# A neighbour search that reads PSUM directly, and a new order of the opening, in a two-layer graph kernel

**Trace summary.** How to read it: one execution, slowest core, us unless ns; L and a number is a source line. 1 busy time by engine, 2 the same in 40 slices (tenths; PEclk the granted TensorE clock), 3 DMA queues, 4 the chain that set the end, 5 groups by cost and what they waited for, 6 DMA issues and landing times.

```text
span 442.0 us, 7913 instructions
## 1 busy us (share of the span) xinstructions
PE 427.5 (97%) x2022; PEld 342.2 (77%) x2022; DVE 407.8 (92%) x690; ACT 351.7 (80%) x689; POOL 192.2 (43%) x582
## 2 busy tenths in 40 slices
PE   6798999999999999999999999999999999999996
PEld 6386778688787878878787887878788787878884
DVE  6989999999999999999999999999999999878454
ACT  3699978879798897979799797969979796994550
POOL 1243453625545452544554353464445346443112
PEclk9599999999999999999999999999999999999999
DMA  8910025264372627245270725427162632212225
GB/s 318 411 62 2 1 92 195 96 212 170 122 260 95 199 88 285 95 172 208 95 270 28 271 95 205 175 96 283 42 246 92 234 147 96 96 76 116 96 95 195
DMA packets 18346, 67.75 MB, mean 153 GB/s; under 512 B 1424, under 2 KB 1808, under 8 KB 18320
## 3 DMA queue, kind: packets, MB, share of 16 engines
q1 hardware_dynamic: 18320, 67.44, 41.5%
HBM read 33.88 MB, written 33.55 MB: 153 GB/s over the span
## 4 chain that ended last, share of the span: by engine, by line
PE 80%; DVE 9%; DMA 4%; issue 4%; ACT 2%; POOL 0%; DVEq 0%; POOLq 0%; SPq 0%; ACTq 0%
PE ps_main L1032 68%; PE ps_fv L1126 9%; DVE stats L721 3%; PE ps_top L1103 3%; DMA x_sb<-x_in 2%; DMA out<-x_sb 1%; DVE h_lo L809 1%; ACT h_f L413 1%; DVE lo_sum L828 1%; ACT h_hi L423 1%; PE ps_main L1043 1%; PE ps_fv L1032 1%; DVE found L698 1%; DVE sim_rest L687 1%; DVE top L693 1%
## 5 line engine op out<-in xcount | busy, mean ns | idle before, releaser
L472 ACT ACTIVATE r_f<-ps_main,relu_bias 128x1024 f32<-128x1024 f32 x64 | 71.3, 1114 | 51.3 <-PE ps_main L1032 46.1
L573 POOL TENSOR_TENSOR h_lo<-h_f,h_hi 128x1024 fp32r<-128x1024 f32 x30 | 76.6, 2553 | 63.4 <-ACT h_hi L423 63.2
L797 DVE SCALAR_TENSOR_TENSOR x_sb<-ps_main,bias,x_sb 128x1024 f32<-128x1024 f32 x62 | 78.9, 1274 | 7.5 <-PE ps_main L1032 6.1
L413 ACT ACTIVATE h_f<-x_sb,neg_mr,rstd 128x1024 f32<-128x1024 f32 x64 | 78.9, 1235 | 8.2 <-DVE neg_mr L740 8.2
L817 DVE SCALAR_TENSOR_TENSOR r_lo<-r_f,r,r_hi 128x1024 fp32r<-128x1024 f32 x64 | 81.9, 1279 | 0.5 <-ACT r_hi L482 0.3
L721 DVE BATCH_NORM_STATS2 stats<-x_sb 128x6 f32<-128x512 f32 x128 | 79.0, 676 | 2.8 <-DMA x_sb<-x_in 2.8
L1032 PE MATMUL ps_main<-h_hi,w_lo 128*128 128x512 f32 x256 | 80.4, 395 | 0.7 <-DVE x_sb L797 0.7
L1032 PE MATMUL ps_main<-h_hi,w_hi 128*128 128x512 f32 x256 | 79.2, 391 | 0.0
L600 POOL TENSOR_TENSOR cols<-h_hi,h_lo 128x2 f32 x256 | 41.3, 203 | 83.2 <-issue 48.5
L1032 PE MATMUL ps_main<-r_hi,w_lo 128*128 128x512 f32 x248 | 76.9, 391 | 0.0
L1032 PE MATMUL ps_main<-r_hi,w_hi 128*128 128x512 f32 x248 | 76.5, 390 | 0.0
(11 more groups left out here) (79 smaller groups left out, 492.6 us busy)
## 6 DMA issues: line engine op xcount, KB each, us to landing
x_sb<-x_in SPq DMA_DIRECT2D x30, 1024.0 KB, 5.1
out<-x_sb SPq DMA_DIRECT2D x30, 1024.0 KB, 4.3
x_sb<-x_in SPq DMA_DIRECT2D x4, 512.0 KB, 4.8
out<-x_sb SPq DMA_DIRECT2D x3, 512.0 KB, 2.7
out<-x_sb SPq DMA_DIRECT2D x2, 256.0 KB, 3.1
w_t<-w_t_in SPq DMA_DIRECT2D x1, 256.0 KB, 8.2
ident<-ident_in SPq DMA_DIRECT2D x1, 64.0 KB, 16.9
bias<-b_in SPq DMA_DIRECT2D x2, 1.0 KB, 7.8
```

Of the source, the lines that this page charges most:

```text
L413: nc.scalar.activation(h_f[:, bb % HS, c], x_sb[:, bb % XS, c], ACT.Relu, bias=neg_mr[:, g, e, c:c + 1], scale=rstd[:, g, e, c:c + 1], acc ...
L472: nc.scalar.activation(r_f[:, e, m], ps_main[:, m * N:(m + 1) * N], ACT.Relu, bias=relu_bias[:, g, m, e:e + 1], scale=1.0 / DEG ** 2, accu ...
L573: nc.gpsimd.tensor_tensor(h_lo[:, bb % HS, c], h_f[:, bb % HS, c], h_hi[:, bb % HS, c].bitcast(F32), ALU.subtract).then_inc(q["h_lo_pool"], 1)
L797: nc.vector.scalar_tensor_tensor(out=part, in0=half, scalar=bias2[:, m:m + 1], in1=part, op0=ALU.add, op1=ALU.add).then_inc(q["out_done"], 1)
```

**Starting point.**

| | before |
|---|---|
| median of 3 runs | 444.16 us (443.65 to 444.4) |
| the profiled execution's own time | 443.83 us |
| its span in the trace | 442.0 us |
| TensorE matmul busy | 427.5 us (97%) |
| VectorE busy | 407.8 us (92%) |
| ScalarE busy | 351.7 us (80%) |
| Pool busy | 192.2 us (43%) |
| mean granted TensorE clock | 0.988 |

**Task.**

```python
def _construct_adj(x, k):                    # k = 8
    fv = x.mean(axis=1)                      # one mean row of 1024 per batch
    nf = fv / norm(fv)
    sim = nf[:, :, None] * nf[:, None, :]
    _, idx = top_k(sim, k + 1)
    idx = idx[..., 1:]                       # eight neighbours, without the first
    adj = zeros.at[b, r, idx].set(1.0)
    adj = maximum(adj, swapaxes(adj, 1, 2)); diagonal = 1
    return adj

def _gc(x, adj, W, b):
    deg = adj.sum(axis=2, keepdims=True)
    return einsum('bij,bjh->bih', adj / deg, x @ W.T + b)

h = maximum(layernorm(x, axis=-1), 0.0)
g = _construct_adj(h, 8)
r = relu(_gc(swapaxes(h, 1, 2), g, adj, b1))
x = x + swapaxes(_gc(r, g, adj, b2), 1, 2)
```

**Modification.** ScalarE's copy of `ps_fv` to `sim` goes; VectorE's first maximum and its replacement, and ScalarE's sign count, read `ps_fv`. The sign count moves behind the replacement, and TensorE waits for the count in place of the copy. In the opening, TensorE gets 46 and 14 more matmuls without use, the first low part goes from VectorE to Pool, and the row sums of batches 0 and 3 are made in two parts. The lists of steps of ScalarE, VectorE and Pool get a new order, in the opening and in the pair.

```diff
-            def copy_sums(s, off):
-                    act.wait_ge(q["fv_ready"], s.pair(off, plus=1))
...
-                    nc.scalar.activation(sim[0:2, 0:N], ps_fv[0:2, :], ACT.Copy).then_inc(q["fv_copied"], 1)
             def count_positive(s, off):
-                    act.wait_ge(q["fv_copied"], s.pair(off, plus=1))
-                    nc.scalar.activation(sign_of[0:2, :], sim[0:2, 0:N], ACT.Sign,
+                    act.wait_ge(q["top_steps"], s.pair(off, 5, 3))
+                    if s.has(off - 4, B):
+                        act.wait_ge(q["flags_ready"], s.pair(off - 4, plus=1))
+                    nc.scalar.activation(sign_of[0:2, :], ps_fv[0:2, :], ACT.Sign,
                                          accum_out=signs[0:2, g:g + 1]).then_inc(q["signed"], 1)
 # ScalarE, pair
                 norm_h(s, 3, 0)
-                norm_h(s, 3, 1)
                 high_h(s, 3, 0)
                 relu_half(s, 0, 0)
+                norm_h(s, 3, 1)
                 high_h(s, 3, 1)
                 small_r8(s, 0)
                 relu_half(s, 0, 1)
-                count_positive(s, 0)
                 high_r(s, 0, 0)
                 relu_tops(s, 0)
-                copy_sums(s, 2)
+                high_r(s, 0, 1)
                 relu_tops(s, 1)
-                high_r(s, 0, 1)
+                count_positive(s, 2)
+                norm_h(s, 4, 0)
                 relu_half(s, 1, 0)
-                norm_h(s, 4, 0)
+                norm_h(s, 4, 1)
                 high_r(s, 1, 0)
                 relu_half(s, 1, 1)
-                norm_h(s, 4, 1)
+                high_h(s, 4, 0)
                 fix_cols(s, 0)
                 fix_cols(s, 1)
-                high_h(s, 4, 0)
+                high_r(s, 1, 1)
                 high_h(s, 4, 1)
-                high_r(s, 1, 1)
 # Pool, opening
+                first_low(0, 0)
 # VectorE, the search
-                    nc.vector.max(top1[0:2], sim[0:2, 0:N]).then_inc(q["top_steps"], 1)
+                    nc.vector.max(top1[0:2], ps_fv[0:2, :]).then_inc(q["top_steps"], 1)
-                    nc.vector.match_replace(out=sim_rest[0:2], in_to_replace=drop1[0:2], in_values=sim[0:2],
+                    nc.vector.match_replace(out=sim_rest[0:2, 0:N], in_to_replace=drop1[0:2], in_values=ps_fv[0:2, :],
 # VectorE, opening (two = batches 0 to 6)
                 bn(two, 4, 1)
+                sum_top(two, 0)
+                bn(two, 5, 0)
+                small_vectors(two, 0)
+                low_h(two, 3, 0)
                 bn_end(two, 4)
-                sum_top(two, 0)
-                low_h(two, 3, 0)
-                small_vectors(two, 0)
-                bn(two, 5, 0)
                 bn(two, 5, 1)
-                bn(two, 6, 0)
+                low_r(two, 0, 0)
                 bn_end(two, 5)
-                low_r(two, 0, 0)
+                fix(two, 0)
                 top_first(two, 2)
...
                 out_half(two, 0, 0)
+                bn(two, 6, 0)
 # VectorE, pair: the list after the change
+                low_r(s, -1, 1)
+                out_half(s, -2, 1)
+                sum_top(s, 0)
                 bn(s, 4, 1)
+                small_vectors(s, 0)
+                copy_delta(s, 0)
                 bn_end(s, 4)
+                least_flag(s)
                 low_h(s, 2, 1)
                 low_h(s, 3, 0)
                 sum_low(s, 2)
                 bn(s, 5, 0)
                 bn(s, 5, 1)
                 sum_low(s, 3)
                 out_half(s, -1, 0)
+                top_first(s, 2)
+                bn_end(s, 5)
+                top_drop(s, 2)
+                variance(s, 4)
+                top_rest(s, 2)
+                out_half(s, -1, 1)
+                shift(s, 4)
+                top_next(s, 2)
+                top_find(s, 2)
                 low_r(s, 0, 0)
+                top_clamp(s, 2)
+                low_r(s, 0, 1)
+                low_r(s, 1, 0)
                 fix(s, 0)
                 fix(s, 1)
+                last_delta(s)
                 out_first(s)
                 bn(s, 6, 0)
 # TensorE, row sums and opening
-                    pe.wait_ge(q["fv_copied"], s.pair(off - 2, plus=1))
+                    pe.wait_ge(q["signed"], s.pair(off - 2, plus=1))
...
                 keep_busy(90)
-                sums(one, 2)
+                pe.wait_ge(q["h_made"], 1)
+                keep_busy(46)
+                sums(one, 2, [0])
+                keep_busy(14)
+                sums(one, 2, [1])
                 sums(one, 3)
                 keep_busy(60)
...
                 top_product(two, 0)
-                sums(two, 3)
+                sums(two, 3, [0])
                 first_product(two, 1, 0)
+                sums(two, 3, [1])
                 first_product(two, 1, 1)
```

More of the change, by code:

```diff
@@ L172, in gnn_kernel @@
         names = """bn_done aggr_done first_eps first_pow first_ready eps_ready pow_ready coef_ready h_made h_hi_ready
-        h_lo_vec h_lo_pool lo_summed fv_ready fv_copied signed
+        h_lo_vec h_lo_pool lo_summed fv_ready signed
         top_steps idx_ready gathered top_summed top_ready bias_ready r8_ready rest_ready delta_ready
@@ L384, in _ @@
         def _(act):
-            def copy_sums(s, off):
-                if s.has(off, B):
-                    act.wait_ge(q["fv_ready"], s.pair(off, plus=1))
-                    if s.has(off - 2, B):
-                        act.wait_ge(q["signed"], s.pair(off - 2, plus=1))
-                    nc.scalar.activation(sim[0:2, 0:N], ps_fv[0:2, :], ACT.Copy).then_inc(q["fv_copied"], 1)
             def count_positive(s, off):
@@ L512, in opening @@
                 norm_h(one, 2, 0)
+                norm_h(one, 2, 1)
                 high_h(one, 2, 0)
-                norm_h(one, 2, 1)
                 norm_h(one, 3, 0)
@@ L517, in opening @@
                 norm_h(one, 3, 1)
-                high_h(one, 3, 1)
                 act.wait_ge(consts_loaded, 48)
                 nc.scalar.activation(w_hi[:], w_t[:], ACT.Copy).then_inc(w_ready, 1)
-                copy_sums(one, 2)
+                high_h(one, 3, 1)
                 norm_h(two, 2, 0)
@@ L524, in opening @@
                 norm_h(two, 2, 1)
+                count_positive(one, 2)
                 high_h(two, 2, 1)
-                count_positive(two, 0)
                 norm_h(two, 3, 0)
@@ L530, in opening @@
                 high_h(two, 3, 1)
+                relu_half(two, 0, 0)
                 act.wait_ge(consts_done, 5)
                 small_r8(two, 0)
-                relu_half(two, 0, 0)
+                high_r(two, 0, 0)
                 relu_tops(two, 0)
-                high_r(two, 0, 0)
-                copy_sums(two, 2)
                 relu_half(two, 0, 1)
                 relu_tops(two, 1)
+                relu_half(two, 1, 0)
                 high_r(two, 0, 1)
-                relu_half(two, 1, 0)
                 high_r(two, 1, 0)
                 relu_half(two, 1, 1)
+                count_positive(two, 2)
                 norm_h(two, 4, 0)
+                fix_cols(two, 0)
+                fix_cols(two, 1)
+                norm_h(two, 4, 1)
                 high_r(two, 1, 1)
-                norm_h(two, 4, 1)
                 high_h(two, 4, 0)
                 high_h(two, 4, 1)
-                fix_cols(two, 0)
-                fix_cols(two, 1)
             opening()
@@ L581, in first_power, with first_low @@
                                         ).then_inc(q["first_pow"], 1)
+            def first_low(b, c):
+                pool.wait_ge(q["h_hi_ready"], C * b + c + 1)
+                nc.gpsimd.tensor_tensor(h_lo[:, b, c], h_f[:, b, c], h_hi[:, b, c].bitcast(F32), ALU.subtract
+                                        ).then_inc(q["h_lo_pool"], 1)
             def power(s, off):
@@ L653, in opening @@
                 low_h(two, 3, 1)
+                power(two, 4)
                 keep_flag(two, 0)
-                power(two, 4)
                 gather(two, 2)
@@ L675, in top_first @@
                 if s.has(off, B):
-                    hold("fv_copied", s.pair(off, plus=1))
-                    nc.vector.max(top1[0:2], sim[0:2, 0:N]).then_inc(q["top_steps"], 1)
+                    hold("fv_ready", s.pair(off, plus=1))
+                    nc.vector.max(top1[0:2], ps_fv[0:2, :]).then_inc(q["top_steps"], 1)
             def top_drop(s, off):
@@ L908, in first_low @@
                 dve.wait_ge(q["h_hi_ready"], C * b + c + 1)
+                if c == b % 2:
+                    dve.wait_ge(q["h_lo_pool"], b)
                 nc.vector.tensor_tensor(h_lo[:, b, c], h_f[:, b, c], h_hi[:, b, c].bitcast(F32), ALU.subtract
@@ L922, in opening @@
                 first_variance(1)
-                first_low(0, 0)
+                first_shift(1)
                 first_high(0, 1)
-                first_shift(1)
                 bn(one, 4, 0)
+                bn(one, 4, 1)
                 bias_parts()
                 first_low(0, 1)
-                bn(one, 4, 1)
+                bn_end(one, 4)
```

(53 more changed lines are left out.)

**Predicted.** TensorE was taken to bound the kernel nearly everywhere, VectorE close behind; the copy's removal gave nothing and the opening 1.0 us, so 444.16 - 1.0 = 443.2 us, range 441.8 to 444.6 us.

**Outcome.** The kernel now needs 8.5% more time.

The changed kernel takes 480.51 us (median of 4 runs, 480.1 to 485.58) against 443.9 us for the kernel before on the same chip (443.38 to 444.4). The ratio is 1.0847, with a 95% interval of 1.0796 to 1.0897: 8.5% slower.

The account below looks back on a forecast made before the run.

Parts of the forecast that it names:

- the new orders keep a packed TensorE stream packed: Pairs: the packed TensorE stream was to keep the opening's 1.0 us to the end, 444.16 to 443.2 us.
- the gain of the opening: Opening: sums and filler matmuls about 1.3 us sooner, update moved by 0.6 to 1.9 us, taken as 1.0 us.
- a tail of 0.15 us a pair: Pairs: TensorE waits for VectorE about 0.15 us in each of 15; 445.5 us; slower had chance 0.15 overall.
- TensorE is the bound with VectorE close behind: From 60 to 200 us: TensorE busy 139.63 of 140 us, VectorE 137.31.
- the removed copy gives nothing by itself: 16 pairs: taking out ScalarE's 1.01 us copy gains nothing alone, as ScalarE has some 22 us free there.
- the 0.5 us of slack a pair: Pairs: VectorE was taken to have about 0.5 us of slack, against 0.1 us more for reading PSUM.
- reading PSUM costs VectorE 0.1 us a pair: Pairs: maximum and replacement from PSUM take 0.05 us more each, estimated from 1.27 against 1.22 us.
- the opening brings the first output update 0.6 to 1.9 us forward: Opening: VectorE's first output update, before at 48.56 us, moves by 0.6 to 1.9 us; 1.0 us taken.
- The search, said to start up to 1 us sooner: Opening: VectorE's search starts up to 1 us sooner, as the 0.97 us wait for the copy goes.
- the added matmuls without use let the row sums run at the high clock: Opening: extra matmuls fill part of a 4.16 us gap; first row sums at 0.49 us a matmul, against 0.27 later.
- The way to a slower time that the prediction named: Pairs: new orders make TensorE wait for VectorE about 0.15 us in each of 15, adding 1.3 us: 445.5 us.

**Why the prediction was wrong.**

**The main cause of the 36.6 us.** In the changed kernel VectorE's low part of the relu stands at the head of its list for a pair, where Pool's full-tile low part of `h` starts 0.1 to 0.8 us before it, in 13 pairs. Both read two tiles in SBUF, and VectorE's instruction does not proceed until Pool's is finished: it takes 2.7 to 3.4 us in place of 1.27 us, and all steps of its kind together 21.1 us longer. Behind it in the new list stands the sum of the gathered columns, on which TensorE waits: TensorE stood 1.8 us for it in most of these pairs, and a pair took 27.6 us in place of 25.5. Of the 36.3 us by which the span of the trace grew, 27.3 us are these 2.1 us in 13 pairs, 8.1 us are pairs in which TensorE's clock fell after such a gap, and 1.9 us lie ahead of the pairs (one slow pair of the kernel before takes 1.0 us off). With nothing altered but a wait that holds Pool's operation back until VectorE's step is done, the kernel took 448.6 us instead of 480.5 us. This agrees with the Trainium skill, "SBUF — State Buffer", section "Who interferes with whom": a VectorE instruction with two SBUF inputs contends with a GpSimd instruction that reads SBUF, the pair of ports that the two engines share is an exclusive lock, and the order of issue decides who blocks. A further kernel, with the low part moved behind the aggregate of batch 4's statistics (478.8 us), showed the symmetry: with Pool 0.06 us ahead VectorE's sum took 3.43 us in place of 1.22, with VectorE 0.03 us ahead Pool's operation took 3.46 us in place of 2.41.

**That the new orders keep a packed TensorE stream packed.** This is the step that failed. The prediction carried the gain of the opening unchanged through 15 pairs; it let the new order of the lists in the pair count for nothing in its sum, apart from a tail of 0.15 us a pair. It took the steps' durations as the trace had them, but the duration of such a step depends on what Pool does at that moment: in place of nothing, the pairs cost 34.4 us. The trace before already showed it: a low part of the relu with 1.87 us and one of Pool's low parts with 3.07 us, both overlapping an operation of the other engine, in the timelines of 50 to 60 us, against 1.27 and 2.41 us undisturbed. Half of Pool's low parts were longer than they need be: 15 of 30 took 2.5 to 3.3 us.

**That TensorE is the bound with VectorE close behind, and the removed copy gives nothing by itself.** Right for the kernel before, and no run speaks against the second half: ScalarE's busy time fell by 11 us and no gain showed, though no run took the copy out alone. With Pool held back, TensorE was busy 139.64 of 140 us again. But the 0.5 us of slack a pair, a mean of VectorE's busy time, is not that of the way to the gathered sum: in that kernel the weight load of the small product stood 13 times for this sum.

**That reading PSUM costs VectorE 0.1 us a pair, 0.05 us for each of two steps.** Right for one of the two and harmless: as medians of 16, the maximum took 1.21 us from PSUM and 1.16 us from SBUF, the replacement 1.20 us from either. The 1.22 us from which the prediction estimated is the maximum in the opening, not that of most pairs.

**That the opening brings the first output update 0.6 to 1.9 us forward, 1.0 us in the end.** Wrong in sign. The update started at 49.65 us in place of 48.56 us, and the first product of batch 2 at 50.97 us in place of 49.88 us. The search, said to start up to 1 us sooner as it no longer waits for the copy, started at 24.02 us in place of 23.09 us. The two steps that the change set beside Pool's operations stood still for 2.2 us (a cast of 2.88 us instead of 0.69) and 1.4 us (a low part of 2.63 us instead of 1.21). Taking both meetings away, on top of Pool's wait, made the median 1.0 us less (447.59 against 448.6 us, with intervals that overlap) and left the product at 51.22 us. That the added matmuls without use let the row sums run at the high clock held only for the first four, 1.13 us in place of 1.97: behind the next gap TensorE ran at the lower clock again. With the meetings away that gap was 3.10 us and the next twelve row sums took 1.9 us for four. With a gap of 3.08 us in a kernel with the same steps up to there (the first low part back on VectorE, the relu's low part behind the aggregate) four of them still ran in 1.10 us, and the product started at 50.27 us. So the meetings and the clock both count in the opening. How much each costs rests on one trace of each kernel.

**The way to a slower time that the prediction named,** TensorE waiting for VectorE in each pair, is what happened, but at 1.8 us and not 0.15 us a wait. On top came TensorE's clock: after four of these gaps the granted clock fell to 0.50, and the pair took 28.8 us (where it was low for about 3 us, twice) or 30.4 us (for over 6 us, twice), 8.1 us in all. Whether a gap of this length brings the clock down was not steady: gaps of 1.76 to 1.92 us elsewhere did not.

**What stays open.** With the meetings gone, the kernel is still 3.8 us slower than before the change. About 2.5 us lie in the pairs (25.8 us against 25.5 us), the rest ahead of them. The trace points to VectorE's order for the pairs: TensorE's weight load for the small product waits 12 times for the gathered sum, which stands behind the relu's low part and an output update. No run moved the sum forward, and none took the new orders of ScalarE and of VectorE apart.

**What to carry to other kernels.**

Before a VectorE instruction with two SBUF operands is moved, lay Pool's timeline beside VectorE's: durations are only fixed as long as the two do not meet, and two lists that repeat can meet in every round, as here in 13 pairs. Steps that read PSUM, and statistics with one input, kept their durations here under a long Pool operation and are what to put there; where the lists cannot be arranged so, a wait on the engine with time to spare can be cheaper than a meeting (here 448.6 against 480.5 us). Single durations far over the others of their group are the sign to look for, and it can stand in the trace before the change is made.

**What the runs showed of the hardware.**

- A cast with a single input, 128 x 1024 float32 in SBUF, also stood still behind Pool's operation (2.88 us instead of 0.69 us). The section "Who interferes with whom" of "SBUF — State Buffer" in the Trainium skill counts the cast among the operations that can take both ports; the trace agrees.
- The output update with one operand in PSUM (1.27 us) and the statistics (0.68 us for 512 columns) ran at full speed under Pool's operation (the update at 154.57 us before the change, the statistics at 210.06 us in the kernel with Pool's wait).
- Small Pool operations stand still as well: the power on 128 x 2 took 1.60 us instead of 0.70 us at 20.43 us in the changed kernel, beside VectorE's low part.
- Two instructions that start within 0.06 us of each other are still served one after the other, and which came first decided 2.1 us of the pair (28.7 against 26.57 us, with the relu's low part behind the aggregate).
- The clock of TensorE does not follow from the length of a gap alone: gaps of 1.82 to 1.89 us were followed by a granted clock of 0.50, others of 1.76 to 1.92 us were not.
